# An SSM layer and a quantized FFN: quantization in quarters, the scan moved, all Gelus behind the square roots

## What was changed

Four things change. On ScalarE the Gelus of groups 0 and 1 go from before the squares and square roots to behind them, with the other six. On VectorE k2 is made in four quarters instead of two halves, and mm2 signals each quarter of its contraction. The scan for chunk b + 1 runs within iteration b, between the token scale and k2, instead of at the start of iteration b + 1. The end of the FFN normalization (fb2) goes ahead of the end of the front normalization (fa2).

```diff
@@ ScalarE, the loop over b
                 if has1:
                     se_k1fm(oi1)
-                    se_gelu(oi1, 0)
-                    se_gelu(oi1, 1)
                 if NCH <= b < NIT:
                     se_sq2(b)
...
                 if has1:
-                    for g in range(2, 8):
+                    for g in range(0, 8):
                         se_gelu(oi1, g)
@@ VectorE, ve_out
-                v.wait_ge(S["m2h"], 2 * (oi + 1))
+                v.wait_ge(S["m2h"], 4 * (oi + 1))
@@ VectorE, ve_back_a
                 D_().then_inc(S["sc2_"], 1)
+                if b + 1 < NIT:
+                    ve_scan(b + 1)
                 v.wait_ge(S["bce"], oi + 1)
-                for half in range(2):
+                for q in range(4):
                     if oi >= 1:
-                        v.wait_ge(S["m2h"], 2 * oi - 1 + half)
-                    hs = h_sb[:, half * 2048:(half + 1) * 2048].rearrange(
-                        "p (m t) -> p m t", m=16)
-                    vs3 = vs2.rearrange("p (m t) -> p m t", m=16)
-                    bcb = sc2bc.unsqueeze(1).broadcast_to([128, 16, 128])
-                    v.tensor_tensor(vs3, hs, bcb, ALU.mult); D_()
-                    v.tensor_scalar(k2[:, half * 2048:(half + 1) * 2048], vs2[:],
+                        v.wait_ge(S["m2h"], 4 * (oi - 1) + q + 1)
+                    hs = h_sb[:, q * 1024:(q + 1) * 1024].rearrange(
+                        "p (m t) -> p m t", m=8)
+                    vq = vs2[:, 0:1024].rearrange("p (m t) -> p m t", m=8)
+                    bcb = sc2bc.unsqueeze(1).broadcast_to([128, 8, 128])
+                    v.tensor_tensor(vq, hs, bcb, ALU.mult); D_()
+                    v.tensor_scalar(k2[:, q * 1024:(q + 1) * 1024],
+                                    vs2[:, 0:1024],
                                     TL["C_t"][:, 0:1], TL["nC_t"][:, 0:1],
                                     op0=ALU.add, op1=ALU.add); D_()
@@ VectorE, the loop over b
+            ve_scan(0)
             for b in range(NIT + 3):
...
-                if b < NIT:
-                    ve_scan(b)
                 if 0 <= oi3 < NCH:
                     ve_out(oi3)
...
                 if b + 1 < NIT:
                     ve_fa1b(b + 1)
-                    ve_fa2(b + 1)
                 if NCH <= b < NIT:
                     ve_fb2(b)
+                if b + 1 < NIT:
+                    ve_fa2(b + 1)
                 if 0 <= oi1 < NCH:
                     ve_back_a(oi1, b)
                 elif b + 1 < NIT:
                     ve_uev(b + 1)
+                    if b + 1 < NIT:
+                        ve_scan(b + 1)
@@ TensorE, te_mm2
-                ti.then_inc(S["m2h"], 1)
+                    if hk % 8 == 7:
+                        ti.then_inc(S["m2h"], 1)
```

## The program it belongs to

```python
u = einsum('bld,nd->bln', layernorm(x), W_in)
h = h * Abar + u_t * Bbar            # a scan over L = 8192
x = x + einsum('bln,dn->bld', h * C, W_out)

def bitlinear(x, w):                 # quant_act: scale = 127 / max|x| over a token
    return einsum('bsi,oi->bso', quant_act(x), quant_weight(w))
x = x + bitlinear(gelu(bitlinear(layernorm(x), w1)), w2)   # 1024 -> 4096 -> 1024
```

## Baseline

| | us |
|---|---|
| time, median of 2 runs (lowest to highest) | 2334.07 (2313.55 to 2354.58) |
| profiled execution, its time | 2322.18 |
| profiled execution, its span (slowest core, core 5) | 2320.6 |
| PE busy | 1279.6 (55%) |
| DVE busy | 1260.9 (54%) |
| ACT busy | 557.0 (24%) |
| L770 (mm2) matmuls, busy | 471.3 |
| L719 (mm1) matmuls, busy, both banks | 335.3 + 267.3 |
| L586 (maximum over h) on DVE, busy | 228.0 |

### One profiled run, no edit

The page is one execution under the profiler, slowest core; times in us unless marked ns, Lnnn a source line. Parts: engine busy times, 40 slices in busy tenths (PEclk is TensorE's granted clock), DMA queues, the critical chain, the costliest instruction groups (busy, mean ns, idle before and its releaser), DMA issues.

```text
span 2320.6 us, 33697 instructions; the slowest of 8 cores (2290.5 to 2320.6 us)
## 1 busy us (share of the span) xinstructions
PE 1279.6 (55%) x12248; PEld 934.1 (40%) x12248; DVE 1260.9 (54%) x1963; ACT 557.0 (24%) x876; POOL 40.3 (2%) x79
## 2 busy tenths in 40 slices
PE   0002222222223577677777776776777776777776
PEld 0001121111112554456555555544555544555563
DVE  3565555443444565655555565556555656556543
ACT  0002222222222322232222223222222222322220
POOL 0000000000000000000000000000000000000000
PEclk9999999999999799998888889999789999999988
DMA  4873434121121000000000010000100000000000
GB/s 137 265 233 134 136 120 144 46 64 55 55 63 46 10 19 19 28 29 19 19 19 19 19 37 19 19 19 19 37 20 19 19 19 27 30 19 19 10 19 19
DMA packets 33896, 120.14 MB, mean 52 GB/s; under 512 B 4996, under 2 KB 4996, under 8 KB 33732
## 3 DMA queue, kind: packets, MB, share of 16 engines
q1 hardware_dynamic: 16740, 56.11, 7.6%
q0 software_dynamic: 10656, 38.80, 5.0%
q10 hardware_dynamic: 6336, 23.07, 3.4%
HBM read 101.19 MB, written 16.78 MB: 51 GB/s over the span
## 4 chain that ended last, share of the span: by engine, by line
PE 46%; DVE 18%; ACT 14%; DMA 10%; issue 8%; ACTq 2%; DVEq 1%; SPq 0%; POOL 0%; POOLq 0%
PE pout L770 20%; PE pm1a L719 12%; PE pm1b L719 8%; DMA vs<-w 4%; DVE vs L611 3%; ACT xnfm L313 3%; DMA h_sb<-w 3%; PE pmisc L744 2%; DMA out_s<-w 2%; DVE k L612 2%; ACT L275 2%; DVE xn L525 2%; ACT L299 2%; ACT h_sb L275 2%; DVE x L464 2%
## 5 line engine op out<-in xcount | busy, mean ns | idle before, releaser
L770 PE MATMUL pout<-t2T,k 128*128 128x512 bf16 x2048 | 471.3, 390 | 5.7 <-DVEq L496 5.7
L719 PE MATMUL pm1a<-k1fm,t1T 128*128 128x128 bf16 x4096 | 335.3, 257 | 139.0 <-ACTq L277 125.8
L719 PEld LDWEIGHTS pm1a<-k1fm,t1T 128*128 128x128 bf16 x4096 | 314.7, 118 | 166.2 <-issue 166.2
L586 DVE TENSOR_REDUCE hred<-h_sb 128x128 f32<-128x4096 f32 x32 | 228.0, 7125 | 153.3 <-ACTq L277 153.3
L770 PEld LDWEIGHTS pout<-t2T,k 128*128 128x128 bf16 x2048 | 199.7, 100 | 254.3 <-issue 32.6
L719 PE MATMUL pm1b<-k1fm,t1T 128*128 128x128 bf16 x4096 | 267.3, 227 | 0.0
L719 PEld LDWEIGHTS pm1b<-k1fm,t1T 128*128 128x128 bf16 x4096 | 253.7, 103 | 0.0
L611 DVE TENSOR_TENSOR vs<-h_sb,sc2bc 128x2048 f32<-128x2048 f32 x64 | 146.7, 2292 | 171.2 <-PE pout L770 104.9
L680 PE MATMUL pT<-identb,k 128*128 128x128 bf16 x512 | 64.7, 306 | 191.8 <-DVEq L468 191.8
L734 PE MATMUL pT<-identb,xn 128*128 128x128 bf16 x512 | 52.7, 265 | 195.8 <-DVEq L545 195.8
L275 ACT ACTIVATE h_sb<-pm1a 128x512 f32<-128x512 f32 x128 | 76.5, 597 | 243.9 <-PE pm1a L719 241.1
(11 more groups left out here) (145 smaller groups left out, 1212.5 us busy)
## 6 DMA issues: line engine op xcount, KB each, us to landing
vs<-w ACTq DMA_DIRECT2D x44, 512.0 KB, 4.8
h_sb<-w SPq DMA_DIRECT2D x42, 512.0 KB, 4.3
xb<-xh SPq DMA_DIRECT2D x32, 512.0 KB, 3.5
xb<-xo SPq DMA_DIRECT2D x32, 512.0 KB, 3.9
out<-out_s POOLq DMA_DIRECT2D x32, 512.0 KB, 3.2
h_sb<-w POOLq DMA_DIRECT2D x21, 512.0 KB, 5.4
out_s<-w POOLq DMA_DIRECT2D x21, 512.0 KB, 5.2
xn<-win SPq DMA_DIRECT2D x1, 256.0 KB
```

The source lines that it names most:

```text
L586: v.tensor_reduce(hred[:, 0:128], h3, AX.X, ALU.max, apply_absolute_value=True)
L719: ti = t.matmul(reg, t1T[:, k * 4096 + m * 128:k * 4096 + (m + 1) * 128], k1fm[oi % 2][:, k * 128:(k + 1) * 128], start=(k == 0), stop=(k ...
L770: ti = t.matmul(pout[:, d * 512:(d + 1) * 512], k2[:, hk * 128:(hk + 1) * 128], t2T[:, hk * 1024 + d * 512:hk * 1024 + d * 512 + 512], sta ...
```

## Expected

A loop across engines, not one full engine, bounds the last 32 iterations. 6.4 - 3.6 = 2.8 us, less about 0.1, gives 2.7 us x 31 = 84 us, so about 2240 us (profiled before: 2322), range 2200 to 2295.

## Measured

The edit saved 1.2% of the run time.

| | before | after |
|---|---|---|
| time, median (lowest to highest), us | 2316.53 (2303.62 to 2396.05), 8 runs | 2283.56 (2280.19 to 2290.89), 9 runs |
| ratio to before, 95% interval | | 0.9877 (0.9856 to 0.9899) |
| profiled execution, its time, us | 2322.18 | 2287.16 |
| its span, us | 2320.6 | 2285.3 |

The change makes the kernel 1.2% faster: 33 us of medians, where 84 us (a time of 2240 us) had been forecast.

What follows compares the result with a forecast made beforehand.

Steps and rivals of the forecast that it cites:

- The direction, and that the first matmul starts early: Whole kernel faster by over 2%, chance 0.80; TensorE's first matmul starts at about 1774.2 instead of 1778.64, 4.4 us earlier.
- Output step 2.9 us earlier: VectorE's output step moves from 1777.01 to about 1774.1 us, as less quantizing follows the second matmul and the scan leaves.
- the forecast's sum of 2.7 us per iteration: Each of the last iterations: first matmul ends 6.4 - 3.6 = 2.8 us earlier, less about 0.1 for extra instructions.
- The two terms that the forecast names, 1.6 and 0.6 us: On VectorE before the output step: 2.29 + 1.35 us of quantizing becomes about 2, and 0.6 us of scan leaves.
- From the output step to the first Gelu about 10 us: On ScalarE, statistics, squares, square roots and two table loads put the first Gelu some 10 us behind the output step.
- Six groups behind the stop instead of four, 3.6 us: In the first matmul on TensorE, six groups instead of four remain after its stop, which is 3.6 us more.
- The way to the other side (a longer stop keeps TensorE at its lower clock): TensorE's lower granted clock costs 3 us per iteration, giving about 2335 us; chance of slower 0.04, within 2% 0.16.
- The forecast stop: TensorE's existing stop in the first matmul, now after two groups, grows from about 4 to 5.7 us each.

## Review

### Why the prediction was only half right

**Main cause.** Of the change's four parts one takes back most of what the others gain. The scan moved off the path is worth 109 us by itself (2317.59 to 2208.79 us); the quarters and the order of the normalizations add 16 us to it (2192.75 us with these three parts), 125 in all. Putting all eight Gelus behind the square roots costs 91 us on top of the other parts: with two Gelus put back in front, the changed kernel takes 2192.75 us instead of 2283.56. With all parts together TensorE stops for 7.6 us in each iteration after two groups of the first matmul (mm1), and behind the stop stand six groups and not four.

**The direction, and that the first matmul starts early: right.** The scan's cast no longer holds up the copy of the input of mm1, which in the sampled iterations now starts 0.7 to 0.9 us ahead of the output step and not 1.6 us behind it.

**Output step 2.9 us earlier: mis-sized, the step that failed.** The forecast put the output step about 2 us behind the end of the second matmul (mm2): a last quarter of k2 would cost about 2 us instead of 2.29 + 1.35, and 0.6 us of scan would leave. Measured from the broadcast of the token scale to the output step, the gain is 12.31 - 10.94 = 1.4 us in the mean, 1.5 less than forecast, and that is about all that the forecast's sum of 2.7 us per iteration is off. It has three parts.

- Where mm2 runs at full clock in both kernels the gain is 11.82 - 9.78 = 2.0 us. The two terms that the forecast names, 1.6 and 0.6 us, give 2.2 and not 2.9: about 0.7 us of the forecast had no cause in its own working.
- About 0.2 us is VectorE. A quarter takes 2.26 us from start to start, so four back to back take 9 us. With mm2 at full clock the last one starts 0.33 us behind the end of mm2, where it starts 0.11 us behind it when it has to wait.
- About 0.7 us is the clock. The second half of mm2 takes up to 10.0 us instead of 7.1, wholly slow in 9 of 30 iterations after and partly in 7 more, so the mean is 1.16 us above 9.78; before, with 8 of 30, it was 0.49 us above 11.82.

**From the output step to the first Gelu about 10 us: right.** It measured 10.0 us (13.8 before). Its 3.8 us of gain, though, was counted as the change of the Gelus' order, and that was wrong. With the scan moved alone and two Gelus still in front, the squares come 3.06 us after the output step and the table load for Gelu ends 9.9 us after it in the mean, since mm1 starts early enough for Gelu 1 to be done by then. The forecast derived the new start of mm1 and did not ask what it does to the old order. While mm1 started late, the move alone brought 26 us (2317.64 to 2291.63 us); once mm1 starts early it costs 91.

**Six groups behind the stop instead of four, 3.6 us: right, and it is the loss.** Table load to the next reduction grew by 14.51 - 10.73 = 3.8 us. It cancels the 3.8 us above, so all that remains is 1.4 - 0.1 = 1.3 us per iteration instead of 2.7. 31 iterations at 1.2 to 1.3 us are 37 to 40 us, against 33 measured by medians and 35 by the profiled spans. That 84 us had been forecast and 33 came is the output step; that it was not the 125 us of the other three parts is the order of the Gelus, which the forecast did not price by itself.

**The way to the other side (a longer stop keeps TensorE at its lower clock): real, priced at 3 us per iteration, and left out of the sum.** When the stop was filled with 6.6 us of matmuls that nothing reads, the granted clock rose from 0.91 to 0.99 and the kernel took 2206.87 us, 77 us less. By the mean period that is 47.1 - 44.4 = 2.7 us per iteration, of which some 2.0 us are the groups right behind the stop (3.45 us for the first instead of 1.95) and 0.8 us mm2. Most of the 2.0 us was already paid before the change: the four groups behind the stop took 10.73 us in the kernel before and 8.9 us where a shorter stop was filled. So only about 0.2 us there and the 0.7 us of mm2 are new, 0.9 us in all. The forecast stop was 5.7 us, the measured one 7.6: the first two groups, now starting at full clock, took 3.7 us and not 5.

The page "TensorE: Matmul & The Clock Gate" of the Trainium skill, section "HAM oscillation — how this bites in real kernels", describes a loop in which a wait between bursts of matmuls lets the clock drop in each step. This trace agrees: 0.50 behind each stop looked at. The section speaks of a wait for DMA; here another engine's result is awaited, and the order of that engine decides how long.

The fourth part of the change, the order of the two normalizations on VectorE, was not run alone. In the timeline of the kernel after, the front normalization ends at 1762.40 us and its transposes start at 1769.68, and VectorE then idles 8.26 us before the reduction over h, so this part stands off the path there.

### What to carry to other kernels

When a change makes one engine start earlier, work out the old order of its neighbours again with the new start: a reordering that pays while the start is late can cost most of what the rest gains once it is early (here 91 of 125 us), and parts of a change should be timed one by one. Add up the terms of a forecast before using their sum: here the two named gave 2.2 us and 2.9 was used. With two banks between producer and consumer, work put in front of the consumer stops the producer after two groups; let the consumer take what is already there and only then turn to the other work. If the producer is TensorE, look for the stop's second price, in the clock of what follows and of a later stage: here it was 2.0 and 0.8 us per iteration.

### What the runs showed of the hardware that had not been expected

- 30 matmuls whose result nothing reads, 6.6 us per iteration in idle time, made the kernel 3.4% faster (2283.56 to 2206.87 us) by raising the granted clock from 0.91 to 0.99; 18 of them made the better order 4.1% faster (2192.75 to 2102.89 us).
- The same program has iterations of two lengths within one execution, in the kernel before 47.7 and 51.3 us, in the kernel after often alternating, 46.8 and 48.7 us. In both, the long ones go with a lower granted clock in the second half of mm2, which takes up to 10.0 us instead of 7.1. After the change that costs 2.7 us, of which some 0.9 come back behind the next stop. Before it the half costs mostly 1.3 us, and the rest comes behind the output step. A stop some 25 us earlier bears on it in the kernel after, since filling it removed most of the slow halves; why they alternate is open.
- Splitting a 128x2048 fp32 multiply with a broadcast into two of 1024 costs little (2.29 us to 2 x 1.23), splitting the fp32 to bf16 two-add step more (1.35 us to 2 x 0.81).
